# A perceptron and the cross attention after it in one block, with the attention's first norms placed among the perceptron's last steps

**Profile.** How to read it: one execution, slowest core, us unless ns; L and a number is a source line. 1 busy time by engine, 2 the same in 40 slices (tenths; PEclk the granted TensorE clock), 3 DMA queues, 4 the chain that set the end, 5 groups by cost and what they waited for, 6 DMA issues and landing times. The chain is left out here.

```text
span 2873.5 us, 48467 instructions
## 1 busy us (share of the span) xinstructions
PE 2442.3 (85%) x16337; PEld 1819.0 (63%) x16339; DVE 1977.2 (69%) x3660; ACT 1631.1 (57%) x4542; POOL 1097.5 (38%) x1551
## 2 busy tenths in 40 slices
PE   4888888887977999989954996999998859997696
PEld 3666666666965666656632774666665537765585
DVE  5999999996234776757789363777776437766655
ACT  6666777772215777755554344877885336654211
POOL 3455685865641111112221312222220045532774
PEclk8988998989988999999986997999999979999698
DMA  8500000004750000000004000000000000000376
GB/s 342 207 1 1 5 12 5 11 9 135 226 162 11 1 1 2 2 8 1 1 8 63 10 1 18 2 1 1 2 1 9 1 18 1 1 1 11 94 222 198
DMA packets 73974, 129.77 MB, mean 45 GB/s; under 512 B 29113, under 2 KB 47361, under 8 KB 69634
## 3 DMA queue, kind: packets, MB, share of 16 engines
q1 hardware_dynamic: 62210, 103.46, 12.0%
q0 software_dynamic: 9216, 19.02, 1.9%
q10 hardware_dynamic: 2304, 4.20, 0.4%
HBM read 69.23 MB, written 57.41 MB: 44 GB/s over the span
## 5 line engine op out<-in xcount | busy, mean ns | idle before, releaser
L1160 DVE TENSOR_TENSOR_SCAN s_state<-s_decay,s_state 128x4096 f32<-128x4096 f32 x32 | 281.5, 8795 | 1.5
L1035 PE MATMUL s_ysumP<-s_state,ident 128*128 128x256 f32 x1024 | 259.4, 401 | 0.0
L2103 ACT ACTIVATE s5a_prob<-s5a_scoreP,s5a_nmax 128x256 f32<-128x256 f32 x512 | 236.0, 482 | 23.0 <-DVE s5a_nmax L2283 21.4
L877 ACT ACTIVATE s_decay<-s_delta,s_aneg 128x255 f32<-128x255 f32 x512 | 211.8, 495 | 50.5 <-POOL s_delta L703 50.2
L2103 ACT ACTIVATE s2s_prob<-s2s_scoreP,s2s_nmax 128x128 f32<-128x128 f32 (+1 forms) x512 | 208.6, 425 | 42.5 <-DVE s2s_nmax L2281 38.8
L1035 PEld LDWEIGHTS s_ysumP<-s_state,ident 128*128 128x128 f32 x1024 | 203.0, 205 | 29.0
L2283 DVE TENSOR_REDUCE s5a_nmax<-s5a_scoreP 128x4 f32<-128x1024 f32 x128 | 156.3, 1221 | 67.0 <-PE s5a_scoreP L2204 64.5
L943 PE MATMUL s_bcP<-s_bc,s_sel 96*128 96x256 bf16 x768 | 135.5, 316 | 66.2 <-DVE s_state L1170 49.7
L2281 DVE TENSOR_REDUCE s2s_nmax<-s2s_scoreP 128x2 f32<-128x256 f32 (+1 forms) x256 | 130.2, 551 | 75.8 <-PE s2s_scoreP L2199 73.6
L1170 DVE TENSOR_TENSOR s_state<-s_state,s_bcP 128x1024 f32<-128x1024 f32 x128 | 149.5, 1216 | 25.3 <-PE s_bcP L943 23.4
L2294 DVE TENSOR_TENSOR s5a_probT<-s5a_probP,s5a_mask 128x768 f32<-128x768 f32 x128 | 122.6, 958 | 62.7 <-PE s5a_probP L2214 61.6
(11 more groups left out here) (681 smaller groups left out, 6350.3 us busy)
## 6 DMA issues: line engine op xcount, KB each, us to landing
sorted<-blank SPq DMA_DIRECT2D x32, 1105.0 KB, 27.8
s_state<-in_m_w SPq DMA_DIRECT2D x40, 512.0 KB, 4.2
s5n_m_w<-in_m_w SPq DMA_DIRECT2D x40, 384.0 KB, 3.8
s_decay<-sorted SPq DMA_DIRECT2D x40, 130.0 KB, 2.8
s5n_m_xin<-sorted SPq DMA_DIRECT2D x40, 130.0 KB, 3.3
s4w_mats<-s_scratch SPq DMA_DIRECT2D x4, 1024.0 KB, 12.8
s_state<-parts SPq DMA_DIRECT2D x8, 256.0 KB, 6.8
s_state<-parts ACTq DMA_DIRECT2D x8, 256.0 KB, 7.3
```

What stands on the lines that cost most here:

```text
L877: ins = nc.scalar.activation(decay[c][:, n, 1:], delta[:, c, 1:], ACT.Exp, scale=aneg[:, c, n:n + 1])
L1035: ins = nc.tensor.matmul(ysumP[:, c, :], ident[:], state[s][:, c, n, :], start=False, stop=(n == NS - 1))
L1160: nc.vector.tensor_tensor_scan(cells, flat(decay[c]), cells, 0.0, ALU.mult, ALU.add).then_inc(S["scanned"], 1)
L2103: ins = nc.scalar.activation(prob[i][:, h, a:b], scoreP[i][:, h, a:b], ACT.Exp, bias=nmax[:, p % 4, h, r:r + 1], accum_out=den[s][:, r, 2 ...
```

**Old kernel.**

| | us |
|---|---|
| Median of 3 runs | 2871.61 (2867.01 to 2872.02) |
| The profiled execution | 2875.24, its span 2873.5 |
| TensorE matmuls busy | 2442.3 (85% of the span) |
| VectorE busy | 1977.2 (69%) |
| ScalarE busy | 1631.1 (57%) |
| GpSimd busy | 1097.5 (38%) |
| mean granted TensorE clock | 0.916 of full speed |

**Computes.**

```python
def _mha(x, y, ..., causal):
    xn = _ln(x, lnx_g, lnx_b)
    yn = _ln(y, lny_g, lny_b)
    q = jnp.einsum('bsc,hcd->bhsd', xn, wq)
    k = jnp.einsum('btc,hcd->bhtd', yn, wk)
    v = jnp.einsum('btc,hcd->bhtd', yn, wv)
    a = jax.nn.softmax(jnp.einsum('bhsd,bhtd->bhst', q, k) * D ** (-0.5), axis=-1)
    ...
    o = o.transpose(0, 2, 1, 3).reshape(x.shape[0], x.shape[1], H * D)
    x_out = x + o @ li1_w + li1_b
    h = jax.nn.gelu(_ln(x_out, ln3_g, ln3_b) @ li2_w + li2_b, approximate=False)
    return x_out + h @ li3_w + li3_b
# twice: self attention (a1, y = x), an affine norm of its result,
# then cross attention (a2, y = the context); H = 16 heads, D = 32
```

**Patch.** The perceptron and the cross attention become two parts of one block. Each hands over a program for each engine, and `run` puts them one after the other in each engine's instruction stream, with no barrier between. Their PSUM buffers are the same eight banks (turnP shares a bank with itemB, outP with oP, hidP with scoreP and probP); TensorE waits for the perceptron's last uses of them ahead of its first scores. The attention's loads are issued right behind those of the perceptron. On VectorE the context's norm and the first statistics of batches 0 and 1 now stand after the sixth group's result (step t = 6 of 0 to 7), and batch 0's second statistics ahead of the last result. GpSimd and ScalarE reach their part of these norms when their perceptron work is done. The other caller of `attend_cross` keeps a block of its own. Changes of indentation are not shown below.

```diff
+def run(nc, ctx, stages):
+    block = ctx.enter_context(nc.Block())
+    @block.sync
+    def _(sp):
+        for stage in stages:
+            stage.sync(sp)
...
+    @block.vector
+    def _(ve):
+        for stage in stages:
+            stage.vector(ve)
...
-def mlp(nc, xres, ident, dram, tag, src, dst):
+def mlp(nc, sc, ident, dram, tag, src, dst, bank, ahead):
...
-        turnP = sc.ps("turnP", [P, W])
-        outP = [sc.ps(f"outP{s}", [P, G, C]) for s in range(2)]
-        hidP = [sc.ps(f"hidP{s}", [P, W]) for s in range(4)]
+    turnP = bank[6]
+    outP = [bank[4 + s].rearrange("p (g c) -> p g c", g=G) for s in range(2)]
+    hidP = bank[0:4]
...
     def on_vector(ve):
...
         for t, s in groups(ve):
             if not within(t, 2) and within(t, 1):
                 st = Steps(ve, S["tail_step"])
             st.begin(t)
             carry(t)
             if not first(t):
                 take(t - 1, 1 - s)
             if within(t, 2):
                 front(t + 2, s)
+            if t == N - 2:
+                ahead.first(ve)
+        ahead.second(ve)
         take(N - 1, (N - 1) % 2)
+    ahead.after += [(S["acted"], N * H), (S["out_used"], N)]
+    return Programs(on_sync, on_gpsimd, on_scalar, on_tensor, on_vector)
...
-def attend_cross(nc, ident, dram, tag, hat, base, dst, D, ln, bias, ctx_ln, affine=None, add_to=None):
+def attend_cross(nc, sc, ident, dram, tag, hat, base, dst, D, ln, bias, ctx_ln, affine=None, add_to=None, bank=None):
...
+    bank = bank or [sc.ps(f"bank{k}", [P, 512])[:] for k in range(8)]
+    scoreP = bank[0:2]
+    probP = [b.rearrange("p (a l) -> p a l", a=2) for b in bank[2:4]]
+    oP = bank[4:6]
+    itemB, itemA = bank[6:8]
...
     def on_tensor(pe):
...
         for n in ("T", "K", "Q0", "V"):
             make(n, 0, 0)
+        for sem, value in ahead.after:
+            pe.wait_ge(sem, value)
         for t, s in batches(pe):
...
+    def context_norm(ve):
+        ve.wait_ge(S["loaded"], LOADED)
+        cst = Steps(ve, S["cstep"])
+        cst.begin(0)
+        cnorm.rows(nc, ve, cst, 0, lambda g: craw[:, g, :], lambda g: chat[:, g, :])
+        cst.sync()
+        nc.vector.tensor_copy(nmax[:, 0, 0:1], chat[:, 0, 0:1]).then_inc(S["chat_ready"], 1)
+        ve.wait_ge(S["chat_ready"], 1)
+    class Ahead:
+        after = []
+        def first(self, ve):
+            context_norm(ve)
+            for b in range(2):
+                prep.stats(ve, st, b, 0)
+        def second(self, ve):
+            prep.stats(ve, st, 0, 1)
+    ahead = Ahead()
     def on_vector(ve):
+        if ctx_ln and not affine:
+            context_norm(ve)
...
         if affine:
-            for b in range(2):
-                prep.stats(ve, st, b, 0)
-                prep.stats(ve, st, b, 1)
+            prep.stats(ve, st, 1, 1)
             prep.stats(ve, st, 2, 0)
         for t, s in batches(ve):
...
+    return ahead, Programs(on_sync, on_gpsimd, on_scalar, on_tensor, on_vector)
...
-        mlp(nc, xres, ident, dram, "s5m_", xo, x)
-        attend_cross(nc, ident, dram, "s5c_", hat, x, xo, 32, True, False, True,
-                     affine=(dram["s5ln2_g"], dram["s5ln2_b"]), add_to=xres)
+        with ExitStack() as own:
+            shared = Scope(nc, own, "s5mc_")
+            bank = [shared.ps(f"bank{k}", [P, 512])[:] for k in range(8)]
+            ahead, cross = attend_cross(nc, Part(shared, "s5c_"), ident, dram, "s5c_", hat, x, xo, 32, True, False, True,
+                                        affine=(dram["s5ln2_g"], dram["s5ln2_b"]), add_to=xres, bank=bank)
+            run(nc, own, [mlp(nc, Part(shared, "s5m_"), ident, dram, "s5m_", xo, x, bank, ahead), cross])
         mlp_route(nc, xres, ident, dram, "s5n_", "m6_", xo, rt, dram["m6_store"], (hat, x), dram["out"])
```

More of the change, by code:

```diff
@@ L1 @@
+import collections
 import itertools
@@ L112, in sem, with _, __init__, sb @@
         return self.sems[-1]
+Programs = collections.namedtuple("Programs", "sync gpsimd scalar tensor vector")
+def run(nc, ctx, stages):
[4 more added lines that the diff above has]
+            stage.sync(sp)
+    @block.gpsimd
+    def _(pool):
+        for stage in stages:
+            stage.gpsimd(pool)
+    @block.scalar
+    def _(ac):
+        for stage in stages:
+            stage.scalar(ac)
+    @block.tensor
+    def _(pe):
+        for stage in stages:
+            stage.tensor(pe)
+    @block.vector
+    def _(ve):
+        for stage in stages:
+            stage.vector(ve)
+class Part:
+    def __init__(self, scope, prefix):
+        self.scope, self.prefix = scope, prefix
+    def sb(self, name, shape, dt=F32):
+        return self.scope.ctx.enter_context(self.scope.nc.sbuf_tensor(self.prefix + name, shape, dt))
+    def ps(self, name, shape, dt=F32):
+        return self.scope.ctx.enter_context(self.scope.nc.psum_tensor(self.prefix + name, shape, dt))
+    def sem(self, name):
+        self.scope.sems.append(self.scope.nc.alloc_semaphore(name=self.prefix + name))
+        return self.scope.sems[-1]
 def load_all(sp, sem, pairs):
@@ L1264, in mlp @@
     H = 4
[L1265 to L1276, removed]
-        turnP = sc.ps("turnP", [P, W])
-        outP = [sc.ps(f"outP{s}", [P, G, C]) for s in range(2)]
-        hidP = [sc.ps(f"hidP{s}", [P, W]) for s in range(4)]
[L1280 to L1329, removed]
-                for c in range(H):
[L1331 to L1404, removed]
@@ new lines, in mlp @@
+    w1 = sc.sb("w1", [P, H, P])
+    b1 = sc.sb("b1", [P, H])
+    w2 = sc.sb("w2", [P, H, C])
+    b2 = sc.sb("b2", [P, C])
+    ln = sc.sb("ln", [P, 2])
+    norm = Norm(sc, "n_", G)
+    xn = [sc.sb(f"xn{s}", [P, G, C]) for s in range(2)]
+    seen = sc.sb("seen", [P, 1])
+    xT = [sc.sb(f"xT{s}", [P, W]) for s in range(2)]
+    act = [sc.sb(f"act{s}", [P, H, W]) for s in range(2)]
+    turnP = bank[6]
+    outP = [bank[4 + s].rearrange("p (g c) -> p g c", g=G) for s in range(2)]
+    hidP = bank[0:4]
@@ new lines, in mlp, with row, rows, groups @@
+    names = ("front_loaded", "loaded", "step", "tail_step", "xn_ready", "turned", "xT_ready", "hidden", "acted", "out", "out_used")
+    S = {n: sc.sem(n) for n in names}
+    def row(buf, t, g):
+        i = t * G + g
+        return buf[:, i, :] if isinstance(i, int) else buf[:, bass.ds(i, 1), :]
+    def rows(buf, t):
+        return buf[:, G * t:G * t + G, :] if isinstance(t, int) else buf[:, bass.ds(t * G, G), :]
+    def groups(eng):
+        for j in range(N // 2):
+            for s in range(2):
+                yield 2 * j + s, s
@@ new lines, in first, with within, on_sync, on_gpsimd @@
+    def first(t):
+        return isinstance(t, int) and t == 0
+    def within(t, d):
+        return not isinstance(t, int) or t + d < N
+    def on_sync(sp):
+        load_all(sp, S["front_loaded"], [(ln[:], dram[tag + "ln"]), (w1[:], dram[tag + "w1"])])
+        load_all(sp, S["loaded"], [(b1[:], dram[tag + "b1"]), (w2[:], dram[tag + "w2"]),
+                                   (b2[:], dram[tag + "b2"].to_broadcast([P, C]))])
+    def on_gpsimd(pool):
+        norm.setup(pool)
+        for t in range(N):
+            norm.root(nc, pool, t)
@@ new lines, in on_scalar, with turn_in @@
+    def on_scalar(ac):
+        def turn_in(t, s):
+            ac.wait_ge(S["turned"], t + 1)
+            wait(ac, S["hidden"], (t - 1) * H)
+            nc.scalar.activation(xT[s][:], turnP[:], ACT.Identity, scale=ln[:, 0:1], bias=ln[:, 1:2]
+                                 ).then_inc(S["xT_ready"], 1)
+        ac.wait_ge(S["front_loaded"], 32)
+        turn_in(0, 0)
+        ac.wait_ge(S["loaded"], 48)
+        for t, s in groups(ac):
+            if within(t, 1):
+                turn_in(t + 1, 1 - s)
+            wait(ac, S["out"], t - 1)
+            for c in range(H):
+                ac.wait_ge(S["hidden"], t * H + c + 1)
+                nc.scalar.activation(act[s][:, c, :], hidP[c][:], ACT.Gelu, bias=b1[:, c:c + 1]).then_inc(S["acted"], 1)
@@ new lines, in on_tensor, with turn, hid, out @@
+    def on_tensor(pe):
+        pe.wait_ge(S["front_loaded"], 32)
+        def turn(t, s):
+            pe.wait_ge(S["xn_ready"], t + 1)
+            wait(pe, S["xT_ready"], t)
+            for g in range(G):
+                ins = nc.tensor.transpose(turnP[:, g * P:(g + 1) * P], xn[s][:, g, :], ident[:])
+            ins.then_inc(S["turned"], 1)
+        def hid(t, s):
+            pe.wait_ge(S["xT_ready"], t + 1)
+            for c in range(H):
+                wait(pe, S["acted"], (t - 1) * H + c + 1)
+                nc.tensor.matmul(hidP[c][:], w1[:, c, :], xT[s][:], start=True, stop=True).then_inc(S["hidden"], 1)
+        def out(t, s):
+            wait(pe, S["out_used"], t - 1)
+            pe.wait_ge(S["acted"], t * H + H)
+            for g in range(G):
+                for c in range(H):
+                    ins = nc.tensor.matmul(outP[s][:, g, :], act[s][:, c, g * P:g * P + P], w2[:, c, :], start=(c == 0),
+                                           stop=(c == H - 1))
```

(252 more changed lines are left out.)

631 lines of the change are left out of this document (204 added, 427 removed).

**Forecast.** The prediction took one chain of small steps, not an engine, to bound the kernel where the change acts. Starting its head 19.1 us earlier, with nothing booked for the clock, gave 2871.6 - 19.1 = 2852.5 us, between 2846 and 2859.

**Effect.** Faster: a run takes 0.67% less time than it did.

| | before | after |
|---|---|---|
| Median | 2871.82 us (2867.01 to 2878.09, 6 runs) | 2854.15 us (2845.14 to 2857.76, 6 runs) |
| Profiled execution, span | 2873.5 us | 2853.1 us |
| TensorE matmuls busy | 2442.3 us | 2432.1 us |
| GpSimd busy | 1097.5 us | 1102.2 us |

The ratio of the kernel after to the kernel before, from all these runs, is 0.9933, with a 95% interval from 0.9915 to 0.9951: some 19 us faster (14 to 24; the medians differ by 17.7 us). The forecast was 2852.5 us. One of the later runs of the kernel before took 2904.83 us at a lower granted clock (0.903), a slower state of the chip, and is left out of every ratio.

What follows compares the result with a forecast made beforehand.

Steps and rivals of the forecast that it cites:

- a chain of small steps on several engines bounds the kernel there: Between perceptron's last result (2302.43 us) and first scores (2342.56): no engine bounds, TensorE has almost nothing to do for 40 us.
- moving its head earlier is paid out in full: Before the first scores: the whole 19.1 us sets the end, since TensorE is busy without a gap from there on.
- The term of 19.1 us: Context's norm on VectorE starts when the sixth group's result is added, at 2292.54 us instead of 2311.63.
- VectorE's new work between batch 0's first and second statistics: Perceptron's carry and one result, three operations of 0.69 us, plus batch 1's first statistics, fit in VectorE's 4.31 us wait.
- 2303 as assumed: Perceptron's end at 2303 us, before the scores near 2323.5, so that the shared banks cost no wait.
- TensorE's clock need not be counted in the sum: After TensorE's gap the clock recovers as before (0.80 in the first 20 us), so nothing is booked for it.
- The rival: In the follow-up filling TensorE's rest: the change's gain is TensorE's clock, so that kernel nears 2854 us; no chance given.
- The forecast's way to a slower kernel: Long attention stretch's clock falls from 1.00 to 0.90, some 200 us become about 222; about 2875 us; slower: chance 0.02.

**Why the prediction was right.**

**The cause, as measured.** The change made the kernel faster by 0.67% (interval 0.49 to 0.85) because it shortened the stretch in which TensorE waited for the cross attention's first norms. From the add of the perceptron's sixth result to the first scores it took 50.71 us before and 32.05 after. Three kernels between the two split these 18.66 us in four steps, each read from one profile:

| what is done | the stretch | less |
|---|---|---|
| the kernel before | 50.71 us | |
| loads issued in the perceptron's block, still two blocks | 44.86 | 5.85 |
| one block: no barrier, GpSimd's setup hidden | 42.12 | 2.74 |
| context's norm ahead of the perceptron's last steps | 36.05 | 6.07 |
| first statistics of batches 0 and 1, and batch 0's second, ahead too: the change | 32.05 | 4.00 |

So 8.59 us come from what surrounded the chain, and 10.07 us from the order on VectorE. The same program measured twice gave 44.86 and 44.90 us, so the steps are far larger than the error of reading them. The times of whole runs go the same way, but tell only the coarse part: 2869.0 and 2862.4 us in two samples of the first step (0.9999 and 0.9970 of the kernel before), 2860.99 for the second (0.9967), 2854.66 for the third (0.9948), 2854.15 for the change (0.9933), against 2871.8 before. By their intervals, which the two samples show to be somewhat too narrow, one block alone is faster than the kernel before and the change faster than one block alone. What the early loads gain, and each step between neighbours, rests on the profiles.

**That a chain of small steps on several engines bounds the kernel there, and that moving its head earlier is paid out in full.** Right. From the first scores to the next perceptron's first activation the kernel before took 262.48 us and the kernel after 262.07. Nothing of the head start is given back.

**The term of 19.1 us, by which VectorE would start the context's norm earlier.** Right: VectorE begins the context's norm 0.60 us behind the start of the sixth result's add, where it had been 19.78 us, so 19.18 us of this distance went. The last scaling was forecast near 2314.1 us and the first scores near 2323.5; they start at 2315.03 and 2324.36. The loads were issued some 65 us ahead and no wait for them is left. The Trainium skill (DMA: Bandwidth & Descriptors, Rules for kernel authors) advises to issue a transfer early and wait on it late. The trace agrees: VectorE's wait of 8.51 us for the loads is gone. With the loads alone issued early only 5.85 us of it went, since GpSimd's setup behind the barrier comes next.

**That VectorE's new work between batch 0's first and second statistics (three perceptron adds and batch 1's first statistics) fits into its old wait of 4.31 us for GpSimd.** This step was a little off, by 0.5 us. Batch 1's first statistics write the buffer that GpSimd still reads for batch 0, and VectorE stood still for 1.74 us ahead of them until GpSimd had its factors. That moved the perceptron's adds beside GpSimd's multiply by the gain and add of the bias. One of VectorE's adds took 1.10 us instead of 0.69, and the two GpSimd operations, for whose result the second statistics wait, took 0.91 + 1.05 = 1.96 us instead of 1.44. So batch 0's second statistics started 5.70 us behind the first ones, not 5.08: 0.52 us of this are GpSimd's slower operations, which ended 5.57 us behind the first statistics instead of 5.05, and the rest VectorE's last add ahead of them. From the first statistics to the last scaling it took 16.07 us instead of 15.53. The stretch is then shorter by the 19.18 us of the earlier start and 0.02 in the context's norm itself, less these 0.54: 18.66 us. The perceptron ended later too, at 2305.99 us and not at 2303 as assumed, which cost nothing: the scores, which reuse its PSUM banks, started 18 us later.

**A cost that the prediction did not have.** GpSimd's setup for the attention now runs beside the perceptron's last norm. Its two fills of 128x512 start 0.09 us before VectorE's four scalings, and these take 1.59 us instead of 1.12. The perceptron's step from the fifth to the sixth result is about 0.47 us longer for it (9.46 instead of 8.98). The two other kernels with one block show 1.59 and 1.60; with two blocks and early loads, where the setup stays behind the barrier, the step took 8.97. It leaves 18.66 - 0.47 = 18.2 us, plus 0.4 us behind the scores. The forecast's 19.1 us had neither this cost nor the 0.54 us above; that it meets the measured 19 us so closely is luck in part, since the interval is 10 us wide.

**That TensorE's clock need not be counted in the sum.** Right in its main point. In both kernels the clock falls to 1.2 GHz (a granted 0.50) while TensorE rests ahead of the first scores and comes back behind the first scores (0.87 before and 0.93 after, in the first 20 us). With TensorE kept busy through the rest and nothing else changed, the granted clock was 1.00 in the 18 us ahead of the first scores and in the 20 us behind them, the stretch shrank only to 48.29 us, and the kernel took 0.9996 (0.9976 to 1.0016) of the time before. The rival, that the gain is the clock's because the rest is shorter, asks for 0.994 and is out. The forecast's way to a slower kernel, a lower clock through the long attention stretch, did not come: over 237 us of it the granted clock was 0.99 in both.

**What stays open.** Runs of one program lie up to 19 us apart, and two profiles of one program already differed by 8.4 us ahead of the changed part. The runs themselves show what this goes with: among 24 runs of the kernel before on one chip the time falls as the mean granted clock rises (correlation -0.97), from 2877.62 us at 0.913 to 2860.37 at 0.922. Of the two profiles the slower one had a granted 0.85 from 1600 to 1800 us where the faster had 0.90. Why the same program is granted different clocks there is not shown. This scatter is why 0.67% has an interval of 0.36 points, and why the split into steps rests on the profile and not on times.

**What to carry to other kernels.**

Where one stage hands over to the next, list what the second one does before its main loop, and ask of each item whether it needs the first one's last result. Here the loads, the setup, the context's norm and the first batches' statistics did not, and only the first two of these were the barrier's fault; issuing the loads early and taking the barrier away gave 8.59 of 18.66 us. Look in the trace for buffers that two of the pulled-up steps share, and for GpSimd work that then runs beside VectorE: these took back about 1 us. If runs scatter by as much as the effect, measure one stretch between two fixed instructions in the profile, beside the times, and look whether the time goes with the granted clock.

**What the runs showed of the hardware.**

Some operations of VectorE and GpSimd slow each other where they overlap, and others do not. Four VectorE scalings of 128x128 took 1.59 us beside GpSimd's fill and 1.12 without; an add of 128x512 took 1.10 us beside GpSimd's multiply and add of 128x256 and 0.69 alone, and these two took 0.91 and 1.05 us instead of 0.72. VectorE's next add, which reads one input from PSUM, started beside the second of them and took its usual 0.69 us. In the kernel before, GpSimd's 128x256 add of 0.72 us and VectorE's two statistics operations of 0.49 us together ran side by side from 2322.8 us with no loss to either. The Trainium skill (SBUF — State Buffer, SBUF: two separate sides) says that the two engines take a shared pair of ports in turns, one holding it for a whole instruction, and names VectorE operations with two SBUF inputs, beside a GpSimd operation that reads SBUF, among those that need it. The slowed add has two SBUF inputs and the one that was not slowed has one, so this agrees with the trace; no run here separates the lock from another cause.

An fp32 matmul of the identity, 128x128, shows in the profile as two records of 0.113 us each at a granted 1.00: 115 of them are 230 records and 25.92 us. A filling of TensorE's rest in the kernel before, sized by one record each, was twice too long and made the kernel slower by 0.8%.
